# Attention weights times values for two key tiles at a time, and a causal mask added by VectorE in single-head units

**Profile.** The page is one execution under the profiler, slowest core; times in us unless marked ns, Lnnn a source line. Parts: engine busy times, 40 slices in busy tenths (PEclk is TensorE's granted clock), DMA queues, the critical chain, the costliest instruction groups (busy, mean ns, idle before and its releaser), DMA issues. The chain is left out here.

```text
span 1925.7 us, 37208 instructions
## 1 busy us (share of the span) xinstructions
PE 1788.6 (93%) x13046; PEld 1327.3 (69%) x13046; DVE 1275.1 (66%) x2528; ACT 1107.3 (58%) x2114; POOL 1168.9 (61%) x1435
## 2 busy tenths in 40 slices
PE   2689989999999988998889999999999998999998
PEld 2445555555555555555467888888888888888887
DVE  6788888778877888778446554454454454566666
ACT  5246656666566656665656666666666676333332
POOL 3455556666667765763446777777777786444443
PEclk9689999999999999999989999999999999999999
DMA  1433434544345444445645666666666664545453
GB/s 54 155 114 108 134 124 131 164 156 141 103 164 164 148 129 148 141 135 167 218 167 181 196 223 207 196 207 214 204 200 209 218 221 157 159 148 153 145 156 99
DMA packets 232322, 310.89 MB, mean 161 GB/s; under 512 B 18986, under 2 KB 197300, under 8 KB 225972
## 3 DMA queue, kind: packets, MB, share of 16 engines
q1 hardware_dynamic: 219892, 275.49, 44.5%
q0 software_dynamic: 12288, 33.57, 5.6%
HBM read 210.12 MB, written 98.86 MB: 160 GB/s over the span
## 5 line engine op out<-in xcount | busy, mean ns | idle before, releaser
L650 ACT ACTIVATE pT<-st_ps 128x512 f32<-128x512 f32 x682 | 371.4, 559 | 298.5 <-PE st_ps L1268 254.4
L928 DVE TENSOR_REDUCE mx<-s_ps 128x1 f32<-128x512 f32 (+3 forms) x704 | 431.2, 637 | 121.9 <-PE s_ps L1242 116.3
L1979 PE MATMUL gu<-xc,w_up_h 128*128 128x512 f32 (+1 forms) x1120 | 336.1, 383 | 1.3 <-POOL w_up_l L1646 0.8
L1240 PE MATMUL s_ps<-k_aug,q_aug 97*128 97x512 bf16 (+3 forms) x1024 | 285.6, 313 | 42.1 <-DVE mx L928 32.3
L1839 DVE TENSOR_TENSOR hf<-sil,gu 128x512 f32<-128x512 f32 (+1 forms) x220 | 143.7, 653 | 266.3 <-ACT sil L1744 266.1
L1266 PE MATMUL st_ps<-q_aug,k_aug 99*128 99x512 bf16 (+1 forms) x992 | 269.8, 305 | 13.7 <-ACT pT L650 13.7
L1842 DVE TENSOR_TENSOR hid_l<-hf,hid_h 128x512 fp32r<-128x512 f32 (+1 forms) x220 | 168.4, 765 | 147.5 <-ACT hid_h L1746 147.5
L1746 ACT ACTIVATE hid_h<-hf 128x512 fp32r<-128x512 f32 (+1 forms) x220 | 133.0, 605 | 180.8 <-DVE hf L1839 180.8
L1979 PEld LDWEIGHTS gu<-xc,w_up_h 128*128 128x128 f32 x1120 | 203.9, 189 | 45.2 <-issue 6.1
L1744 ACT ACTIVATE sil<-gu 128x512 f32<-128x512 f32 (+1 forms) x220 | 123.8, 563 | 187.5 <-PE gu L1979 187.4
L1240 PEld LDWEIGHTS s_ps<-k_aug,q_aug 97*128 97x128 bf16 x1024 | 101.4, 100 | 184.1 <-DVE mx L928 110.9
(11 more groups left out here) (260 smaller groups left out, 4071.4 us busy)
## 6 DMA issues: line engine op xcount, KB each, us to landing
early_raw<-in_L_ffn_w_dram SPq DMA_DIRECT2D x60, 512.0 KB, 6.5
w_raw<-in_L_ffn_w_dram SPq DMA_DIRECT2D x57, 512.0 KB, 5.7
part_scr<-parts SPq DMA_DIRECT2D x64, 384.0 KB, 5.2
q_aug<-part_scr SPq DMA_DIRECT2D x192, 128.0 KB
k_aug<-part_scr SPq DMA_DIRECT2D x192, 128.0 KB
early_raw<-expert_rows SPq DMA_DIRECT2D x34, 512.0 KB, 3.8
expert_results<-yo SPq DMA_DIRECT2D x32, 512.0 KB, 3.3
x_sb<-in_L_attn_x_dram SPq DMA_DIRECT2D x16, 512.0 KB, 4.2
```

The lines of the kernel that those rows point to most:

```text
L650: fn(pT[:, j % 2, h:h + heads, 0:w], unit_view(column_bank(b, u), heads, w), ACT.Exp).then_inc(exp_done, 1)
L928: vec.tensor_reduce(mx[:, q, h:h + heads], unit_view(s_ps[(NU * b + u) % 3], heads, keys), AX_X, ALU.max).then_inc(s_max, 2)
L1240: mm(v[:, n], q_aug[par][0:ROWS_S, h0 + n, P * q:P * (q + 1)], k_aug[par][0:ROWS_S, h0 + n, 0:keys], start=True, stop=False)
L1979: last = mm(gu[m % 2][:, a, 0:width(n)], w_up[wpar][x][:, a, c, P * m:P * (m + 1)], xc[par][:, y, c, 0:width(n)], start=k == 0, stop=k == ...
```

**Old kernel.**

| what | value |
|---|---|
| median of 3 runs | 1922.16 us (1921.89 to 1925.6) |
| profiled execution: its own time, its span | 1927.47 us, 1925.7 us |
| TensorE matmul (PE) busy | 1788.6 us, 93% of the span |
| VectorE (DVE) busy | 1275.1 us, 66% |
| ScalarE (ACT) busy | 1107.3 us, 58% |
| GpSimd (POOL) busy | 1168.9 us, 61% |
| granted TensorE clock, mean | 0.975 |
| row maxima, `mx<-s_ps`, all shapes | 704 instructions, 431.2 us |
| masks of the row scores, `s_ps<-cmask` | 1024 matmuls, 204.2 us |
| weights times values, `oT<-pT` | 2048 records, 193.0 us |

**Reference program.**

```python
Q, K, V = relu(x @ Wq + bq), relu(x @ Wk + bk), relu(x @ Wv + bv)
scores = einsum('bqhd,bkhd->bhqk', Qh, Kh) / sqrt(dh)
scores = where(key_mask == 0, NEG, scores)
scores = where(tril == 0, NEG, scores)
attn = softmax(scores, axis=-1) * query_mask
out = einsum('bhqk,bkhd->bqhd', attn, Vh)
```

**Modification.**

`weigh` runs once for a pair of key tiles, eight matmuls in a row in place of twice four. `pT` becomes four buffers, one for each key tile, so an exponential waits for the weighing of the same tile pair of the group before. The rows of `v_aug` lose their zero padding: each head has 17 columns (16 values and the one), and the 32 columns that a matmul loads run on into the next head's; the rows of `oT` that this fills are not read. In row-score units of one head (512 or 384 keys) the mask matmul is gone, and VectorE's maximum becomes a `tensor_tensor_reduce` that adds a bf16 row of zeros and the mask, writes the sum back to the bank and takes the maximum. In units of two or four heads one matmul with the mask broadcast over the heads comes before the scores.

```diff
@@ -129,9 +129,10 @@
         identf, identb = plan["ident"], sb("identb", [P, P], BF16)
-        cmask = sb("cmask", [P, 2, P], BF16)
+        masks = sb("masks", [P, 2 * C + 2 * P], BF16)
+        cmask = masks[:, 2 * C:].rearrange("p (a n) -> p a n", n=P)
         half, norm_consts = sb("half", [P, NT]), sb("norm_consts", [P, 3, NT])
-        zeros = sb("zeros", [P, 1, C])
+        zeros = masks[:, 0:2 * C].bitcast(F32).rearrange("p (a c) -> p a c", a=1)
         bv_b = sb("bv_b", [P, C])
         rbias_b = sb("rbias_b", [P, E])
         one = sb("one", [1, 1])
...
@@ -160,16 +161,17 @@
         vtmp = sb("vtmp", [P, NT, C])
         q_aug = [sb(f"q_aug{i}", [P, H, S], BF16) for i in range(2)]
         k_aug = [sb(f"k_aug{i}", [P, H, S], BF16) for i in range(2)]
-        v_aug = [sb(f"v_aug{i}", [P, NT, H, 32]) for i in range(2)]
+        v_rows = [sb(f"v_aug{i}", [P, NT * H * (D + 1) + 32 - D - 1]) for i in range(2)]
+        v_aug = [v[:, 0:NT * H * (D + 1)].rearrange("p (t h e) -> p t h e", t=NT, h=H) for v in v_rows]
         mx = sb("mx", [P, NT, H])
         nm = sb("nm", [P, 2, NT, 2, HH], BF16)
         negT = sb("negT", [2 * HH, 2, S], BF16)
-        pT = sb("pT", [P, 2, GH, S])
+        pT = [sb(f"pT{j}", [P, GH, S - P * j]) for j in range(NT)]
         oTs = sb("oTs", [P, 2, S])
         rsum = sb("rsum", [P, NT, GH])
-        brow, browp, rw_sb = oTs[0:1, 0], oTs[0:1, 1], pT[0:E, 0, 0, 0:C]
+        brow, browp, rw_sb = oTs[0:1, 0], oTs[0:1, 1], pT[0][0:E, 0, 0:C]
         y = sb("y", [P, NT, C])
         logits = sb("logits", [P, B, NT, E])
...
@@ -233,7 +235,8 @@
                       for g in range(GROUPS) for j in range(NT)}
         last_unit = {(g, j): max(u for u, v in enumerate(st_units) if v[:2] == (g, j))
                      for g in range(GROUPS) for j in range(NT)}
-        NPV = GROUPS * NT
+        PAIRS = NT // 2
+        NPV = GROUPS * PAIRS
         AT_NEG = (26, 2)
         AT_ROWS = (22, 29, 37, 4)
...
@@ -646,11 +649,11 @@
                 w = S - P * j
                 await_(act, st_scored, NU * b + u + 1)
                 if u == first_unit[g, j]:
-                    await_(act, pv_done, NPV * b + NT * g + j - 1)
-                fn(pT[:, j % 2, h:h + heads, 0:w], unit_view(column_bank(b, u), heads, w), ACT.Exp).then_inc(exp_done, 1)
+                    await_(act, pv_done, NPV * b + PAIRS * (g - 1) + j // 2 + 1)
+                fn(pT[j][:, h:h + heads], unit_view(column_bank(b, u), heads, w), ACT.Exp).then_inc(exp_done, 1)
             def copy_out(b, g):
-                await_(act, pv_done, NPV * b + NT * (g + 1))
+                await_(act, pv_done, NPV * b + PAIRS * (g + 1))
                 await_(act, o_ps, GROUPS * b + g - 1)
                 fn(oTs[:, g % 2], oT[:], ACT.Copy).then_inc(ot_copied, 1)
...
@@ -744,11 +747,11 @@
             _, setup_mark, setup, _ = chain(dve, setup_sem, 0)
             vec.memset(ones[:], 1.0).then_inc(ones_ready, 1)
-            vec.memset(v_aug[0][:, :, :, D + 1:32], 0.0)
-            vec.memset(v_aug[1][:, :, :, D + 1:32], 0.0)
+            vec.memset(v_rows[0][:, NT * H * (D + 1):], 0.0)
+            vec.memset(v_rows[1][:, NT * H * (D + 1):], 0.0)
             vec.memset(v_aug[0][:, :, :, D:D + 1], 1.0)
             vec.memset(v_aug[1][:, :, :, D:D + 1], 1.0)
-            vec.memset(zeros[:], 0.0)
+            vec.memset(zeros, 0.0)
             vec.memset(bothb[:, GT], 0.0)
             for e in range(E):
                 setup_mark(vec.memset(countdown[:, e:e + 1], float(E - e)))
...
@@ -925,8 +928,13 @@
             def row_maximum(b, u):
                 q, h, heads, keys = s_units[u]
                 await_(dve, s_scored, NU * b + u + 1)
-                vec.tensor_reduce(mx[:, q, h:h + heads], unit_view(s_ps[(NU * b + u) % 3], heads, keys), AX_X, ALU.max
-                                  ).then_inc(s_max, 2)
+                bank = s_ps[(NU * b + u) % 3]
+                if heads == 1:
+                    vec.tensor_tensor_reduce(bank[:, 0:keys], bank[:, 0:keys], masks[:, 2 * C + P - keys:2 * C + P], 1.0,
+                                             LOWEST, ALU.add, ALU.max, mx[:, q, h:h + 1]).then_inc(s_max, 2)
+                else:
+                    vec.tensor_reduce(mx[:, q, h:h + heads], unit_view(bank, heads, keys), AX_X, ALU.max
+                                      ).then_inc(s_max, 2)
             def minus_maxima(b, tt):
...
@@ -1236,10 +1244,13 @@
                 await_(pe, s_max, 2 * (NU * b + u - 2))
                 q, h0, heads, keys = s_units[u]
                 v = unit_view(s_ps[(NU * b + u) % 3], heads, keys)
+                if heads > 1:
+                    mm(v[:, :, keys - P:keys], identb[:], cmask[:, 0:1].to_broadcast([P, heads, P]), start=True,
+                       stop=False, skip_group_check=True)
                 for n in range(heads):
-                    mm(v[:, n], q_aug[par][0:ROWS_S, h0 + n, P * q:P * (q + 1)], k_aug[par][0:ROWS_S, h0 + n, 0:keys],
-                       start=True, stop=False)
-                    last = mm(v[:, n, keys - P:keys], identb[:], cmask[:, 0], start=False, stop=True)
+                    last = mm(v[:, n], q_aug[par][0:ROWS_S, h0 + n, P * q:P * (q + 1)],
+                              k_aug[par][0:ROWS_S, h0 + n, 0:keys], start=heads == 1, stop=n == heads - 1,
+                              skip_group_check=True)
                 last.then_inc(s_scored, 1)
             def maxima_rows(b, tt):
...
@@ -1268,17 +1279,18 @@
                     last = mm(v[:, n, 0:P], identb[:], cmask[:, 1], start=False, stop=True)
                 last.then_inc(st_scored, 1)
-            def weigh(b, par, g, j):
-
-                if (g, j) == (0, 0):
+            def weigh(b, par, g, pair):
+
+                if (g, pair) == (0, 0):
                     await_(pe, vaug_done, b + 1)
-                await_(pe, exp_done, NU * b + last_unit[g, j] + 1)
-                if j == 0:
+                await_(pe, exp_done, NU * b + last_unit[g, 2 * pair + 1] + 1)
+                if pair == 0:
                     await_(pe, ot_copied, GROUPS * b + g)
-                for n in range(GH):
-                    last = mm(oT[32 * n:32 * (n + 1), P * j:S], v_aug[par][:, j, GH * g + n],
-                              pT[:, j % 2, n, 0:S - P * j], start=j == 0, stop=j == NT - 1,
-                              tile_position=(0, 32 * n), skip_group_check=True)
+                for j in (2 * pair, 2 * pair + 1):
+                    for n in range(GH):
+                        at = (D + 1) * (H * j + GH * g + n)
+                        last = mm(oT[32 * n:32 * (n + 1), P * j:S], v_rows[par][:, at:at + 32], pT[j][:, n],
+                                  start=j == 0, stop=j == NT - 1, tile_position=(0, 32 * n), skip_group_check=True)
                 last.then_inc(pv_done, 1)
             def output_rows(b, g):
...
@@ -1391,15 +1403,15 @@
                         ranks(group_at(i))
                     if maxima:
                         row_scores(i + 1, 1 - par, s)
-                    if tail and s < 2:
-                        weigh(i - 1, 1 - par, GROUPS - 1, NT - 2 + s)
+                    if tail and s == 1:
+                        weigh(i - 1, 1 - par, GROUPS - 1, PAIRS - 1)
                     if attend:
                         column_scores(i, par, s)
                         for g in range(GROUPS):
-                            for j in range(NT):
-
-                                if last_unit[g, j] + 2 == s:
-                                    weigh(i, par, g, j)
+                            for pair in range(PAIRS):
+
+                                if last_unit[g, 2 * pair + 1] + 2 == s:
+                                    weigh(i, par, g, pair)
             iterations(pe, body)
```

More of the change, by code:

```diff
@@ L342, in fill_ends @@
                     end = sp.snap(end_reg)
-                    sp.dma_start(expert_rows[bass.ds(end, S), :].rearrange("(t p) c -> p t c", p=P), zeros[:].to_broadcast([P, NT, C])
+                    sp.dma_start(expert_rows[bass.ds(end, S), :].rearrange("(t p) c -> p t c", p=P), zeros.to_broadcast([P, NT, C])
                                  ).then_inc(filled, 16)
@@ L766, in _ @@
             vec.tensor_copy(identb[:], identf[:])
-            vec.tensor_copy(cmask[:], cmaskf).then_inc(consts_dve, 1)
+            vec.tensor_copy(cmask, cmaskf).then_inc(consts_dve, 1)
             wst = qf[:].rearrange("p a (c n) -> p a c n", c=NC)
```

**Estimate beforehand.** TensorE was taken to bound the attention. Of some 48 us saved there, 36 were kept, the rest lost as VectorE and TensorE hinder each other: 1886 us, range 1850 to 1930.

**Outcome.** The edit hardly moved the run time (+0.29%).

The changed kernel took 1931.47 us (median of 19 runs, 1927.09 to 1936.71), the kernel before 1926.16 us in 19 runs beside it. The ratio is 1.0029, with a 95% interval from 1.0021 to 1.0037: slower by 0.3%. The profiled execution's span is 1928.3 us, against 1925.7.

A forecast was written before the change was run, and what follows sets the result against it.

The forecast's parts named there:

- What bounds the attention: Attention: TensorE sets the pace, busy 281.2 of 300 us, with 3.5 us of slack a sequence against VectorE's 10.
- What TensorE would save: TensorE in attention: 512 mask matmuls gone, 30 us, plus 12 to 25 us from paired weighing; 40 to 55 in all.
- Pairs as a pure saving: Weighing on TensorE: 128 fewer entries save 12 to 25 us; longer bursts starve VectorE now and then.
- What VectorE would pay: Maxima on VectorE: 512 reductions become two-operand instructions, 30 to 100 ns more each, 15 to 50 us.
- The way to the other side: VectorE's fused maximum takes 1.2 us at 512 columns, 60 us a sequence; about 1990 us. Chance of slower: 0.17.

The follow-up runs named there:

- the masks alone: Kernel before with only row scores, row maximum and masks buffer of the changed kernel, weighing unchanged: 1924.6 us, ratio 1.000.
- the pairs alone: Kernel before with only the weighing changed (key-tile pairs, a buffer each, unpadded value rows), masks as they were: 1931.41 us, ratio 1.0035.

**Why the prediction was wrong.**

**What bounds the attention: wrong, and this is the step that failed.** The prediction said that TensorE sets the pace, because it was busy 281.2 of 300 us, and so kept 36 of some 48 us saved. The main cause of the outcome is that a loop of dependences across four engines sets it. A sequence's normalised rows are transposed and projected on TensorE, split on ScalarE and GpSimd, GpSimd then works through the small and the wide operations of the next layer norm, and TensorE, in its program order, waits for those rows (`xn`). One turn takes 53.19 us before the change and 53.3 after (in two sequences of four; the other two take 57 and 59 us in both kernels). The numbers that show it: TensorE lost 47.8 us of work and the kernel got 0.3% slower; leaving two GpSimd operations out, about 4.3 us of 37 busy in a sequence, took the unchanged kernel from 1924 to 1903 us, measured side by side; and with ten small GpSimd operations of the loop's other part left out as well, in both kernels, the change brought a gain that it had failed to bring, 1899.5 to 1880.0 us.

The prediction was closer than its result suggests, and wrong once more behind the loop. Before the change TensorE waited only 0.3 us a turn for the normalised rows, and with the two GpSimd operations left out this turn fell by no more than 0.5 us, to 52.68, and TensorE was the next limit, right behind; most of what that kernel gained came from every fourth sequence (58.8 to 54.2). But TensorE's work does not come off the turn one for one. With the two GpSimd operations left out of both kernels the change brought 8 us of 47.8, and with the ten small ones left out too, 19.5. By TensorE's waits with the two left out, a turn has 3.0 us less work and 2.3 us more waits: for a transposed mask that ScalarE copies (0.3 to 1.3 us) and for a bank that VectorE empties (0.2 to 1.6). These two waits are read from traces; no run took them away.

The Trainium skill, Perfetto Trace Analysis, section Identifying the Most-Contended Engine, says that the busy share of matmuls is no good measure of how close TensorE is to its peak, because pipelined matmuls look smaller in the trace, and has one look at the weight loads too. The trace agrees so far that the share misled: at 93% busy, with weight loads at 69%, 48 us less work had no effect. The reason shown here is another one, the loop, and the rule alone would not have named it.

**What TensorE would save: right.** 40 to 55 us were forecast and 47.8 came: 17.9 with the masks alone (1788.6 to 1770.7) and 28.6 with the pairs alone (1760.0). The split was off both ways, and the good sum is in part luck. The masks were put at 30 us, from 0.06 us each, and gave 17.9 of busy time; the pairs were put at 12 to 25. Part of the difference may be how busy time is counted, as overlapping matmuls count once.

**Pairs as a pure saving: wrong.** The prediction counted 12 to 25 us for fewer entries into the weighing and only a vague cost of longer bursts. With the pairs alone the kernel took 1931.4 us, ratio 1.0035. The weighing of the first key tile had run, for 1.0 us, while TensorE had to wait anyway for VectorE to empty a bank. In pairs it runs after that wait and pushes the next projection back by 0.86 us. With the pairs alone a turn becomes 0.4 us longer, 53.61 in place of 53.19. The masks alone came out even (1924.6 us, ratio 1.000) and give a turn back 0.2 us (52.99), so both together make 53.3: some 0.14 us a turn is left, about 2 us in 16 sequences (an estimate).

**What VectorE would pay: the low end was right.** 15 to 50 us were forecast, 20.9 measured (1275.1 to 1296.0). The fused instruction takes 709 ns at 512 columns against 686 for the plain maximum, and its separate accumulator read 142 ns, most of which overlaps with what comes next: two fused ones in a row start 0.65 us apart, two plain ones 0.60. It is not what ate the gain: with the plain maximum put back, and the mask left out of it, the kernel took 1927.1 us, ratio 1.0015, still not faster than before.

**The way to the other side: wrong in kind.** It was a slow fused instruction, at 1.2 us, with a time of 1990 us. The time did end on the other side, at 1931.5, by another way: no gain to start with, and a small loss by order and clock.

**A second loss: the clock.** The windows view of the changed kernel, around one pair of transposes (TensorE's busy time comes first behind the length, the granted clock third from the end):

```profile
608.00:612.00 4.00, 4.00 (x39) 2.07 (x37) 3.72 (x11) 3.51 (x7) 3.84 (x3) 1.00 0.50 156
612.00:616.00 4.00, 1.75 (x13) 1.04 (x12) 2.39 (x9) 2.80 (x5) 3.20 (x3) 0.94 0.68 211
616.00:620.00 4.00, 4.00 (x21) 2.59 (x25) 3.52 (x9) 1.74 (x4) 0.00 (x0) 0.50 0.38 113
```

In four microseconds TensorE is busy for 1.75, as it waits for `xn` and then for `y`, whose rows VectorE takes out of the bank that TensorE needs next; in the next four the granted clock is 0.50, which is 1.2 GHz in place of 2.4. That sequence took 56.3 us where its like at full clock took 53.3. The sequence ahead of it took 54.8, at a mean clock of 0.97. These two turns cost 4.5 us over 53.3, more than the 3.7 us by which the first 14 `xn` of the changed kernel span longer than before. With the plain maximum put back two such turns took about 56 us each, and their twins at full clock 53.2, no longer than before the change. From 150 to 900 us the mean granted clock was 0.99 before and 0.97 after, 0.98 with the masks alone and 0.99 with the pairs alone. So the idle time that a saving leaves can itself cost time. The Trainium skill, Perfetto Trace Analysis, section Matmul Optimizations, says that the matmul engine scales power by utilization and that matmuls should run back to back; the trace agrees, by the rows just above. In the changed kernel's trace the clock so weighs at least as much as the order; over all runs the two were not separated. With the pairs alone none of these turns was slow, and the order alone made each 0.4 us longer.

**What to carry to other kernels.**

In a kernel whose engines each follow a fixed order, an engine that is 93% busy need not set the pace: look for a milestone that comes once per iteration on every engine, take its period, and follow the chain round one turn; only work on that chain is worth time. A cheap test is to leave out a few operations of the suspected chain on a lightly loaded engine and see whether the time moves. Then ask what comes next: here 4.3 us off the loop gave a turn 0.5 to 1.3 us before TensorE's order with its waits was the limit. Before merging two bursts into one, look at what the first was filling: work that sits in a forced wait is free, and moved out of it, it is not.

**What the runs showed of the hardware.**

- The fused add, maximum and write-back on VectorE is two instructions in the trace: the main one (709 ns at 512 columns, from and to PSUM) and a read of the accumulator (142 ns). The Trainium skill, VectorE: DVE Perf Modes, section Two Vector instructions with no wait between them, states that an operation with an accumulator output is two instructions, and the trace agrees.
- A bf16 mask broadcast over heads as the moving operand costs by its columns: from the start of such a matmul to the next start it is 0.11 us for 256 columns (404.00 to 404.11 in the changed kernel) and 0.22 for 512 (432.99 to 433.21).
- Eight 32-bit weighings in a row, 512 and 384 columns wide, hold TensorE for 1.65 us; as two bursts of four they held it for 1.00 and 0.78.
